# Residual sum as a TensorE product in an eight-core conv and cumulative-attention kernel

### What is the reference?

```python
# per sample n: x is (C=128 channels, T*V=1600 positions), 8 heads of 16 channels
xn = group_norm(x, 32 groups)                      # per sample and group of 4 channels
w = Wa @ xn + ba
w_sq = w * w
denom = maximum(cumsum(w_sq, positions), 1e-12)
tmp = sum_over_head(w_sq / denom + denom_bias) * temp
Pi = softmax(tmp, positions)                       # one row of 1600 for each head
dots = cumsum(w_sq * Pi, positions) / (cumsum(Pi, positions) + 1e-8)
y = -(w * Pi) / (1 + dots)
y = Wp @ y + bp
out = x + relu(y + xn)
```

### Which lines change?

The residual that ScalarE wrote into PSUM becomes a TensorE product of x with a diagonal matrix, built by GpSimd for each sample; its bias moves into the relu or the maximum that follows. The output of every sample is projected in quarters of 400 columns in the two banks of `out_unit` in turn. The `e` rows of samples 5, 6 and 7 go to `w_unit`, which the first products have left by then. The last sample is worked in quarters from the addend to the store. The finals of samples 0 and 5 move from VectorE to ScalarE (relu) and GpSimd (adding x). Most filler products of TensorE at the start go (52 to 10), and all orders of steps are new.

```diff
-FINAL_ON_ACT = [1, 2, 3, 4]
-Y_ON_DVE = [(7, 1)]
+FINAL_ON_ACT = [0, 1, 2, 3, 4, 5]
+Y_ON_DVE = [(7, 3)]
...
-LEFT_UNIT_FROM = 4
...
+RES_ON_PE = [0, 1, 2, 3, 4, 5, 6, 7]
+QUARTERED = [7]
+OUT_QUARTERED = [0, 1, 2, 3, 4, 5, 6, 7]
+E_FROM = 5
...
     "PE": """
-        fill.30 mean.0 var.0 fill.3 wide.0.0 bias.0 mean.1 var.1 wide.0.1 bias.1 fill.6.1 mean.2 wide.1.0
...
-        proj.5.1 erow.7.1 proj.6.0 urow.7.0 proj.6.1 urow.7.1 proj.7.0 proj.7.1
+        fill.2.1 fill.2 fill.2 mean.0 var.0 fill.2.1 wide.0.0 bias.0 mean.1 var.1 wide.0.1 bias.1 wide.1.0
...
+        sums.7 resp.5.1 erow.6.1 proj.5.1 resp.5.2 urow.6.0 proj.5.2 resp.5.3 proj.5.3 resp.6.0 urow.6.1
+        erow.7.0 resp.6.1 proj.6.0 proj.6.1 erow.7.1 erow.7.2 resp.6.2 proj.6.2 urow.7.0 resp.6.3 proj.6.3
+        erow.7.3 urow.7.1 resp.7.0 urow.7.2 proj.7.0 resp.7.1 proj.7.1 urow.7.3 resp.7.2 resp.7.3 proj.7.2
+        proj.7.3
...
     "DVE": """
...
-        a.5.1 lnu.6 ratio.7.1 scan.5.1 max.7 maxh.7 a.6.0 ebias.7 scan.6.0 a.6.1 d.7 scan.6.1 final.5.0
-        lnu.7 a.7.0 scan.7.0 a.7.1 final.5.1 scan.7.1 final.6.0 final.6.1 y.7.1 final.7.0 final.7.1
...
+        max.7 a.5.1 scan.5.1 maxh.7 ebias.7 a.6.0 scan.6.0 a.6.1 scan.6.1 d.7 lnu.7 a.7.0 scan.7.0 final.6.0
+        a.7.1 final.6.1 a.7.2 scan.7.1 scan.7.2 final.6.2 final.6.3 a.7.3 scan.7.3 final.7.0 final.7.1 y.7.3
+        final.7.2 final.7.3
...
     "POOL": """
...
+        urest.6 addx.3.0 ulo.6 y.5.0 addx.3.1 minus.7 erest.7 y.5.1 addx.4.0 elo.7 y.6.0 addx.4.1 y.6.1
+        urest.7 ulo.7 addx.5.0 y.7.0 y.7.1 addx.5.1 y.7.2
...
-        def z_unit(n, h):
-            return (w_unit if h and n >= LEFT_UNIT_FROM else out_unit)[:, 0:HALF]
+        def z_at(n, c):
+
+            lo, hi = out_chunks(n)[c]
+            at = (c % 2) * BANK if len(out_chunks(n)) == 4 else 0
+            return out_unit[:, at:at + hi - lo]
...
+        def e_unit(n):
+            return w_banks if n >= E_FROM else scan_unit
...
+            def residual_product(n, c):
+                if c == 0:
+                    pe.wait_ge(resid_done, RES_ON_PE.index(n) + 1)
+                if n == 0:
+                    pe.wait_ge(bias_w_done, len(STATS))
+                    pe.wait_ge(mr_done, len(STATS))
+                wait_out_unit(pe, n, c)
+                at, end = out_chunks(n)[c]
+                for lo, hi in pieces(0, end - at):
+                    nc.tensor.matmul(z_at(n, c)[:, lo:hi], residual[n][:, :], xt[n][:, at + lo:at + hi],
+                                     start=True, stop=False, skip_group_check=True)
...
-            def ln_g(n, h):
-
-                act.wait_ge(a_done, 2 * n + 2)
...
+            def ln_g(n, c):
+
+                before, c_before = unit_before(n, c)
+                if n < E_FROM:
+                    act.wait_ge(a_done, count(n, min(c + 2, last(n)) if n in QUARTERED else last(n)))
...
-            def relu(n, h):
-
-                act.wait_ge(o_ps, 2 * n + h + 1)
-                act.activation(half(wt[n], h), z_unit(n, h), ACT.Relu).then_inc(relu_done, 1)
+            def relu(n, c):
+
+                if n in RES_ON_PE:
+                    act.wait_ge(bias_o_done, group_of(n) + 1)
+                act.wait_ge(o_ps, count(n, c, out_chunks))
+                act.activation(out_chunk(wt[n], n, c), z_at(n, c), ACT.Relu,
+                               bias=bias_o[:, n:n + 1] if n in RES_ON_PE else 0.0).then_inc(relu_done, 1)
...
+            def residual_matrix(n):
+                pool.wait_ge(late, LATE)
+                share, done = (rstd, rstd_done) if n in FINAL_ON_ACT else (rstd1, rstd1_done)
+                pool.wait_ge(done, group_of(n) + 1)
+                pool.tensor_scalar(residual[n][:, :], mat["ident"], share[:, n:n + 1], 1.0, ALU.mult,
+                                   ALU.mult).then_inc(resid_done, 1)
```

More of the change, by code:

```diff
@@ L105, in upto, with cut_in, chunks, out_chunks @@
 def upto(n, h, but=()):
[L107 to L120, removed]
+    at = (n, 1 if h is None else h)
+    return 2 * at[0] + at[1] + 1 - sum(b <= at for b in but)
+def cut_in(width):
+    return [(at, at + width) for at in range(0, TV, width)]
+def chunks(n):
+    return cut_in(QUARTER if n in QUARTERED else HALF)
+def out_chunks(n):
+    return cut_in(QUARTER if n in QUARTERED or n in OUT_QUARTERED else HALF)
+def last(n, of=chunks):
+    return len(of(n)) - 1
+def count(n, c, of=chunks, among=None):
+    return sum(len(of(i)) for i in range(n) if among is None or i in among) + c + 1
+def count_but(n, c, but):
+    return count(n, c) - sum(at <= (n, c) for at in but)
+def chunk_over(n, hi, of=chunks):
+    return next(c for c, (_, end) in enumerate(of(n)) if end >= hi)
+def unit_before(n, c, of=chunks):
+    fine, finer = len(of(n)) == 4, n and len(of(n - 1)) == 4
+    banks = 2 if fine else 1
+    if c >= banks:
+        return n, c - banks
+    return n - 1, last(n - 1, of) - (1 if n and fine and finer and c == 0 else 0)
 def pieces(lo, hi):
@@ L181, in conv_preact @@
         wa_scaled = [sb(f"wa_scaled{n}", [C, C]) for n in range(N)]
+        residual = {n: sb(f"residual{n}", [C, C]) for n in RES_ON_PE}
         bn = sb("bn", [C, N, 4, 6])
@@ L203, in conv_preact, with unused @@
         spare_ps = ps("spare_ps", [C, BANK])
-        scan_half = scan_unit[:, :, 0:QUARTER]
-        unused = spare_ps[:, 0:1].broadcast_to([C, HALF])
+        w_banks = w_unit[:, :].rearrange("p (j c) -> p j c", c=BANK)
+        def unused(width):
+            return spare_ps[:, 0:1].broadcast_to([C, width])
         STAT_MEAN, STAT_DEV, STAT_VAR, STAT_BIAS = (i * N for i in range(4))
@@ L267, in conv_preact @@
         LATE = 16 * len(late_loads)
+        FINAL_ON_DVE = [n for n in range(N) if n not in FINAL_ON_ACT]
+        RES_ON_ACT = [n for n in range(N) if n not in RES_ON_PE]
         DMA_SAMPLES = [n for n in range(N) if n not in DIRECT]
@@ L289, in wait_spread_before @@
             if earlier:
-                engine.wait_ge(done, 2 * earlier[-1] + 2)
+                engine.wait_ge(done, count(earlier[-1], last(earlier[-1])))
         @block.sync
@@ L339, in u_stack, with wait_result, store_chunk @@
                 sp.dma_start(stack_u[n % 2][:, :, :], bounce[1, n % 2].rearrange("p r j c -> (p r) j c")).then_inc(u_stacked[n], 16)
+            def wait_result(n, c):
+                if n in FINAL_ON_ACT:
+                    sp.wait_ge(x_added, count(n, c, chunks, FINAL_ON_ACT))
+                else:
+                    sp.wait_ge(o_done, count(n, chunk_over(n, chunks(n)[c][1], out_chunks), out_chunks, FINAL_ON_DVE))
             def store(n):
[L342 to L345, removed]
+                wait_result(n, last(n))
                 sp.dma_start(out_v[n, :, :], wt[n][:, :]).then_inc(stored, 16)
[L348 to L353, removed]
+            def store_chunk(n, c):
+                wait_result(n, c)
+                sp.dma_start(chunk(out_v[n], n, c), chunk(wt[n], n, c)).then_inc(stored, 16)
             steps = {"oute": e_part_out, "stacke": e_stack, "outu": u_part_out, "stacku": u_stack, "store": store,
-                     "storeh": store_half}
+                     "storeh": store_chunk}
             stores = 0
@@ L366, in one, with fill_heads, fill_rows @@
                 return nc.tensor.matmul(at, weights, rhs, start=True, stop=True, skip_group_check=True)
+            def fill_heads(n, k):
+                if n:
+                    pe.wait_ge(u_done, n)
+                    pe.wait_ge(s_chan_done, n)
+                for _ in range(k):
+                    one(head_ps[:, FILL_AT:], zeros[:, 0:C], zeros[:, FILL_AT:])
+            def fill_rows(n, k):
+                if n:
+                    pe.wait_ge(rg_done, count(n - 1, last(n - 1)))
+                for i in range(k):
+                    one(scan_unit[:, i % 2, FILL_AT:], zeros[:, 0:C], zeros[:, FILL_AT:])
             def fill(k, unit=0):
@@ L410, in wide @@
                 for lo, hi in pieces(0, HALF):
-                    last = nc.tensor.matmul(w_unit[:, lo:hi], wa_scaled[n][:, :],
+                    mm = nc.tensor.matmul(w_unit[:, lo:hi], wa_scaled[n][:, :],
                                             xt[n][:, h * HALF + lo:h * HALF + hi], start=True, stop=True)
-                last.then_inc(w_ps, 1)
+                mm.then_inc(w_ps, 1)
             def heads(n):
@@ L444, in sums, with spread_stacked @@
                 one(chan_ps[:, 1:2], mat["eps_to_chan"], esum[:, n:n + 1]).then_inc(sums_done, 1)
-            def spread_stacked(n, h, stack, overwrite):
-                for j in (2 * h, 2 * h + 1):
+            def spread_stacked(n, c, unit, stack, overwrite):
+                lo, hi = chunks(n)[c]
+                for j in range(lo // QUARTER, hi // QUARTER):
                     for q in range(PER_QUARTER):
-                        last = nc.tensor.matmul(scan_unit[:, j % 2, q * SIX:(q + 1) * SIX], sel_w(q),
-                                                upper(stack[n % 2][:, j, :]), start=overwrite and q == 0, stop=True,
```

(111 more changed lines are left out.)

182 lines of the change are left out of this document (100 added, 82 removed).

### What does the profiler show before the change?

One profiled execution on the slowest core, in us unless ns is written; L12 is line 12 of the kernel. 1 busy time (PEld: TensorE's weight loads), 2 busy tenths in 40 slices (PEclk: granted clock), 3 DMA queues, 4 the chain that ended last, 5 costly groups with the idle time before them and its releaser, 6 DMA issues.

```text
span 158.3 us, 3272 instructions; the slowest of 8 cores (155.8 to 158.3 us)
## 1 busy us (share of the span) xinstructions
PE 120.3 (76%) x953; PEld 75.7 (48%) x953; DVE 124.8 (79%) x153; ACT 111.8 (71%) x163; POOL 67.3 (42%) x92
## 2 busy tenths in 40 slices
PE   5986849977786988679867959675968558697770
PEld 2444435535555657535634636353644334375530
DVE  0528697999999988999999798989789397249642
ACT  3014747559769889989999988999587956734740
POOL 0000560303030203358924919679417995582400
PEclk9999975899999699999999987999557995569999
DMA  4999997000000011322135322522211715005455
GB/s 131 228 303 267 362 338 256 15 0 0 0 0 4 15 43 40 72 58 71 34 83 196 86 48 55 199 87 65 56 50 31 260 39 207 0 2 226 192 207 207
DMA packets 9537, 17.93 MB, mean 113 GB/s; under 512 B 5456, under 2 KB 6992, under 8 KB 9520
## 3 DMA queue, kind: packets, MB, share of 16 engines
q1 hardware_dynamic: 9520, 17.72, 35.3%
HBM read 9.33 MB, written 8.40 MB: 112 GB/s over the span
## 4 chain that ended last, share of the span: by engine, by line
DVE 26%; PE 24%; issue 21%; ACT 13%; DMA 8%; SPq 3%; DVEq 1%; ACTq 0%
DMA x<-in_x 8%; DVE g L807 7%; DVE g L798 6%; PE out_unit L505 6%; PE w_unit L411 5%; PE scan_unit L450 4%; ACT scan_unit L599 4%; PE scan_unit L460 3%; DVE cum L748 3%; ACT r L606 3%; DVE bn L729 2%; PE out_unit L366 2%; DVE cum L755 2%; ACT cum L569 2%; SPq L301 2%
## 5 line engine op out<-in xcount | busy, mean ns | idle before, releaser
L707 POOL TENSOR_TENSOR w<-w,r 128x800 f32<-128x800 f32 x15 | 31.3, 2088 | 10.6 <-ACT r L606 10.5
L411 PE MATMUL w_unit<-x,wa_scaled 128*128 128x512 f32 (+1 forms) x64 | 27.4, 555 | 4.3 <-ACT g L554 2.5
L505 PE MATMUL out_unit<-w,wp_neg 128*128 128x512 f32 (+1 forms) x48 | 23.4, 621 | 1.2 <-ACT out_unit L625 1.2
L729 DVE BATCH_NORM_STATS2 bn<-x 128x6 f32<-128x400 f32 x32 | 16.1, 563 | 9.0 <-DMA x<-in_x 9.0
L599 ACT ACTIVATE scan_unit<-g,s_chan 128x800 f32<-128x800 f32 x16 | 14.9, 932 | 9.2 <-DVE g L798 8.2
L798 DVE SCALAR_TENSOR_TENSOR g<-g,scan_unit 128x800 f32<-128x800 f32 x16 | 15.6, 977 | 4.3 <-PE scan_unit L450 2.4
L411 PEld LDWEIGHTS w_unit<-x,wa_scaled 128*128 128x128 f32 x64 | 11.8, 203 | 15.0 <-issue 14.8
L560 ACT ACTIVATE w<-w_unit,bias_w 128x800 f32<-128x800 f32 x16 | 14.8, 922 | 4.5 <-PE w_unit L411 4.5
L606 ACT ACTIVATE r<-scan_unit 128x800 f32<-128x800 f32 x16 | 13.4, 836 | 4.6 <-PE scan_unit L450 2.8
L748 DVE TENSOR_TENSOR_SCAN cum<-g,cum,spare_ps 128x800 f32<-128x800 f32 x8 | 15.0, 1877 | 0.7 <-ACT g L554 0.5
L565 ACT ACTIVATE cum<-cum,ln_floor 128x1600 f32<-128x1600 f32 (+2 forms) x10 | 13.6, 1356 | 2.7 <-DVE cum L748 2.7
(11 more groups left out here) (70 smaller groups left out, 200.5 us busy)
## 6 DMA issues: line engine op xcount, KB each, us to landing
x<-in_x SPq DMA_DIRECT2D x7, 800.0 KB, 14.8
out<-w SPq DMA_DIRECT2D x7, 800.0 KB, 3.8
bounce<-parts_e SPq DMA_DIRECT2D x18, 50.0 KB
bounce<-parts_u SPq DMA_DIRECT2D x18, 50.0 KB
stack_e<-bounce SPq DMA_DIRECT2D x6, 150.0 KB, 2.5
stack_u<-bounce SPq DMA_DIRECT2D x6, 150.0 KB, 2.6
x<-in_x SPq DMA_DIRECT2D x2, 400.0 KB, 4.2
out<-w SPq DMA_DIRECT2D x2, 400.0 KB, 2.4
```

The source lines that it names most:

```text
L411: last = nc.tensor.matmul(w_unit[:, lo:hi], wa_scaled[n][:, :], xt[n][:, h * HALF + lo:h * HALF + hi], start=True, stop=True)
L505: last = nc.tensor.matmul(z_unit(n, h)[:, lo:hi], wp_neg[:, :], wt[n][:, h * HALF + lo:h * HALF + hi], start=False, stop=True, skip_group_ ...
L707: pool.tensor_tensor(half(wt[n], h), half(wt[n], h), half(rt[n], h), ALU.mult).then_inc(y_pool, 1)
L729: last = dve.bn_stats(bn[:, n, q, :], xt[n][:, q * QUARTER:(q + 1) * QUARTER])
```

### How fast was the old version?

| | before |
|---|---|
| median of 2 runs | 159.99 us (159.49 to 160.49) |
| the profiled execution's own time | 159.82 us |
| span of its slowest core | 158.3 us (the eight: 155.8 to 158.3 us) |
| mean granted TensorE clock of that core | 0.892 |
| VectorE busy | 124.8 us (79%) |
| ScalarE busy | 111.8 us (71%) |
| GpSimd busy | 67.3 us (42%) |

### Faster or slower?

New time over old: 0.9539, so faster.

| | before | changed |
|---|---|---|
| median | 159.46 us (158.91 to 160.52, 10 runs) | 152.33 us (151.65 to 153.63, 12 runs) |
| ratio, 95% interval | | 0.9539 (0.9507 to 0.9570) |
| span of the slowest core in the profile | 158.3 us | 150.5 us |
| mean granted TensorE clock of that core | 0.892 | 0.955 |
| VectorE, ScalarE, GpSimd busy | 124.8, 111.8, 67.3 us | 121.2, 102.7, 82.2 us |

The kernel became 7.1 us faster. Some executions find the cores of one die a little slower; the ratios leave these out, the profile of the changed kernel is such a one by 1% (median span 149.4 us on the slower die, 147.8 on the other), and where that of own banks alone on the kernel before is one, core 4 of the undisturbed die is read.

A forecast was written before the change was run, and what follows sets the result against it. VectorE was taken to pace the middle and a serial chain to bound the end. 160 us less 5 at the end, less 2 for VectorE's final, plus 2 for TensorE gave 155 us, range 150.5 to 161 us.

The forecast's parts named there:

- 5 us gained at the end: End of the kernel: earlier first addend 3 to 4 us, shorter chain some 4 us, less 2 to 3 us for GpSimd.
- Own banks for the late e rows: Sample 7: first addend starts once VectorE is through with sample 6 and the u rows, 3 to 4 us earlier.
- Quarters shorten the chain behind that addend: Sample 7, first addend to start of last final: quarters shorten the serial 14.1 us chain by some 4 us.
- a late GpSimd: End: GpSimd, with two more finals and three quarters of y, delays u parts and last y, costing 2 to 3 us.
- The middle comes out even: Middle, paced by VectorE: about 2 us gained on VectorE, 2 us charged for spreads queueing behind projections on TensorE.
- VectorE's lost final: Middle: VectorE loses one final of two halves near 0.99 us each, about 2 us gained.
- a fuller TensorE: Middle: spreads that VectorE needs queue behind projections on TensorE; 2 us charged.
- TensorE becomes almost full: Behind the first 20 us: 16 more products, 25 to 48 us, raise TensorE from 104.5 to near 130 us busy.
- the strongest way to the other side: Clock stays low in long stretches, TensorE becomes bottleneck at 104.5 + 48 us; about 168 us; slower overall had chance 0.19.
- ScalarE bounds little: ScalarE loses 16 residual halves of 1.015 us but gets more, smaller relus; it bounds little.

### Why the prediction came out in its range with its terms off

The forecast was 155 us (150.5 to 161), faster; it came to 152.33 us, 7.1 us less than before. The forecast added up 5 us gained at the end, and 2 us gained and 2 us lost in the middle.

The main cause of the measured gain: the e rows of samples 5, 6 and 7 (the exponentials of the softmax, spread back to all channels, which VectorE's addend reads) no longer share two PSUM banks with ScalarE's Ln and Exp. With this alone undone, in unchanged orders, the changed kernel took 161.2 us instead of 152.33, and VectorE and ScalarE waited for each other again, up to 4.43 and 5.66 us at a time. From the end of sample 4's second running sum to that of sample 7 the eight cores took 34.7 to 37.2 us in the kernel before and 37.1 to 37.2 us with this alone undone. In the six kernels with banks of their own no core took longer than 33.6 us: 29.7 to 30.8 us in the changed kernel, 32.0 to 32.2 us with the residual of every sample on ScalarE, 30.9 to 32.2 us with sample 7 in halves.

The banks are not sufficient by themselves. On the kernel before, with own banks, the outputs of samples 4 to 7 in `out_unit` in quarters and the residual still by ScalarE, the last running sum ended 4.0 us sooner and the kernel still took 162.55 us: ten output quarters were left when the last sum ended, and 13.5 us passed from there to the last final, against 8.4 us before and 5.8 us in the changed kernel (139.89 to 145.72 us). The residual as a product is not what shortens this end: with the residual of all samples on ScalarE, in the orders of the changed kernel, it was 5.5 us. It is the orders and sample 7 in quarters (in halves 9.8 us). What the product was needed for is the stretch up to sample 4, where its loss cost 13.1 us with all outputs in quarters. Whether own banks in a better order would have done without it stays open.

- Own banks for the late e rows, forecast to bring the first addend of sample 7 forward by 3 to 4 us: this is the term that was mis-sized. It came 9.7 us sooner (130.79 for 140.46 us). On the kernel before the banks alone gave 4.0 us on the same reading, as forecast. In the changed kernel they gave 6.7 us (137.50 us with shared banks), and the other parts of the change 3.0 us. The forecast looked at the wait of sample 7 alone, but samples 5 and 6 are freed as well: the running sums were 2.6 us ahead by sample 5, 5.3 by sample 6 and 7.3 by sample 7.
- Quarters shorten the chain behind that addend by some 4 us, less 2 to 3 us for a late GpSimd: this missed. With sample 7 in halves the chain to the last final took 19.6 us, in quarters 14.9, and the time rose from 152.33 to 155.58 us, so the quarters are worth their price. But the kernel before, in halves, had 15.1 us (140.46 to 155.56). The forecast had the late GpSimd, but nothing for the outputs that lose `w_unit`: in the changed kernel with sample 7 in halves TensorE waited 4.6 us for finals to free `out_unit`, which it did not in the kernel before. GpSimd was late as well: it turned to the u parts of sample 7 at 133.66 us, though VectorE had formed them by 130.62. The two shares were not separated.
- What was lost behind the last final was not in the forecast: 4.8 us pass from there to the end instead of 2.7. GpSimd's last addition of x, which ends at 141.99 us, holds back the store of sample 5 and behind it that of sample 6. With the store of sample 6 issued first the kernel took 150.08 us, 2.2 us less. That this is the size forecast for a late GpSimd is chance; the way is another.
- The middle comes out even: on the slowest core it held to 0.1 us (sample 4 at 110.0 us in both). By the median of the eight cores the changed kernel was some 2 us ahead there (107.8 for 110.0 us). That 2 us are won by VectorE's lost final and 2 us lost to a fuller TensorE was argued, not shown.
- TensorE becomes almost full: held for the end, 36.45 of 37 us from 108 to 145 us. Behind the first 20 us it was busy 114.6 us of 130.5, where the forecast had near 130. That it would then be slow was the strongest way to the other side (about 168 us at half clock). It fell: the granted clock was 1.00 from 60 to 140 us on every core. With 8 residual quarters moved back to ScalarE TensorE was busy 31.04 of 37 us and the kernel took 152.86 us; that move also made ScalarE late by 1.6 us for the first addend of sample 7, so TensorE may still cost the end about 1 us.
- ScalarE bounds little, as the forecast had it, was not shown: from 60 to 80 us it was busy 19.01 of 20 us, more than VectorE with 18.63. With the residual back on it, beside 24 relu quarters, the kernel took 167.09 us, 13.1 us of the loss by the end of sample 4's running sum.

So the sum was near by some luck: 6 us too little for the first addend stand against 1 to 2 us of a chain that did not get shorter and 2 us at the stores.

The Trainium skill (Perfetto Trace Analysis, Matmuls) says that independent groups of matmuls should rotate through different PSUM banks, so that the reading of one overlaps the products of the next. The trace agrees for `out_unit` in alternating quarters: while ScalarE's relu read one quarter of sample 5 (from 123.51 us, 0.59 us), TensorE's product for the next started at 123.83 us. Where the e rows shared their banks with ScalarE's steps, those of sample 6 waited 1.63 us for ScalarE's Exp to leave them, and the kernel took 8.9 us more.

### What carries over to other kernels?

When two stages of different engines take turns in the same PSUM banks, look for banks that an earlier phase has left, and count the gain for every sample that takes turns there, not for the last one alone. Check at once what the freed path runs into next, and what the banks' former user now waits for: here the earlier sums were worth nothing as long as the outputs lagged behind in their order. An engine without a gap in the chain of waits is a suspect, not a verdict; take work away from it and see, and look where that work lands. Look also whether a store that waits for a slow engine holds back another that is ready.

### What did the runs show of the hardware that was not expected?

- The clock at the start differs from core to core. From 20 to 40 us the eight cores of the kernel before, with 52 filler products, had a granted clock of 0.83 to 1.00; seven cores of the changed kernel, with 10, had 0.69 to 0.84 and the profiled one 1.00, followed by 0.74 from 40 to 60 us. No run changed the fillers alone; the changed kernel was not behind at sample 4.
- Later in the kernel before the clock was 0.76 from 100 to 140 us with TensorE busy 14.8 and 14.3 of each 20 us, and 1.00 in the changed kernel with 19.2 and 19.7. With the e rows back in shared banks it was also 1.00 from 120 to 140 us, where TensorE was busy 15.7 us.
- A bias held in a tile costs ScalarE time: the relu of 400 columns took 591 ns (mean of 24) with it and 493 ns without, where the residual was on ScalarE. The Trainium skill (ScalarE: Activation LUTs, What ACT_TABLE_LOAD costs) puts each such operand at about 93 ns; the runs agree, 98 ns.
- The four last stores of 200 KB took 4.5 us (median) to land where two of 800 KB were issued 0.9 us before the first, and 3.3 us where one of these had gone ahead; a store of 400 KB took 2.4 us in the kernel before.
